# Two DMA queues for the gate/up pieces 9 to 27 of a gated cross-attention and FFN block

**Trace summary.** How to read it: one execution, slowest core, us unless ns; L and a number is a source line. 1 busy time by engine, 2 the same in 40 slices (tenths; PEclk the granted TensorE clock), 3 DMA queues, 4 the chain that set the end, 5 groups by cost and what they waited for, 6 DMA issues and landing times.

```text
span 154.3 us, 1995 instructions; the slowest of 8 cores (152.8 to 154.3 us)
## 1 busy us (share of the span) xinstructions
PE 94.1 (61%) x673; PEld 62.5 (40%) x673; DVE 89.8 (58%) x210; ACT 79.6 (52%) x118; POOL 4.5 (3%) x10
## 2 busy tenths in 40 slices
PE   0000698037999996566448655756476647676674
PEld 0000343035788884454336434544322112233253
DVE  0776898989489967447375365553654231243253
ACT  3077995556068766355454455535545243325453
POOL 1001008000000000000000000000000000000000
PEclk9999999955699999999999999999999999999999
DMA  5999999999999999999999999999999999999982
GB/s 171 260 278 308 341 327 331 319 357 350 312 359 357 297 342 348 329 338 350 342 357 333 342 346 338 329 321 350 319 314 310 342 357 332 350 329 331 331 285 82
DMA packets 8795, 49.44 MB, mean 320 GB/s; under 512 B 977, under 2 KB 1873, under 8 KB 3794
## 3 DMA queue, kind: packets, MB, share of 16 engines
q1 hardware_dynamic: 8786, 49.32, 96.1%
HBM read 48.80 MB, written 0.52 MB: 320 GB/s over the span
## 4 chain that ended last, share of the span: by engine, by line
DMA 58%; PE 20%; issue 10%; ACT 5%; DVE 5%; POOL 1%; POOLq 0%; DVEq 0%
DMA stage<-in_down 41%; DMA stage<-in_gate_up 17%; PE ps L293 11%; PE ps L263 6%; ACT w L340 3%; PE ps L315 2%; PE ps L273 1%; DVE x_row L573 1%; DVE stats L422 1%; ACT a_q L355 1%; ACT aT L360 1%; PE ps L252 1%; DVE gate L479 0%; ACT y_parts L376 0%; DVE y L580 0%
## 5 line engine op out<-in xcount | busy, mean ns | idle before, releaser
L293 PE MATMUL ps<-xT,w 128*128 128x256 f16 x448 | 54.5, 281 | 20.8 <-ACT w L340 19.9
L340 ACT CAST w<-stage 128x1024 f16<-128x1024 int32 (+5 forms) x53 | 45.7, 866 | 41.2 <-DMA stage<-in_down 21.8
L468 DVE CAST w<-stage 128x1024 f16<-128x1024 int32 (+5 forms) x53 | 30.7, 581 | 50.0 <-DMA stage<-in_down 25.2
L293 PEld LDWEIGHTS ps<-xT,w 128*128 128x128 f16 x448 | 43.7, 101 | 31.5 <-ACT w L340 13.1
L315 PE MATMUL ps<-w,hid 128*128 128x512 f16 (+1 forms) x112 | 23.8, 354 | 13.0 <-DVE w L468 11.8
L315 PEld LDWEIGHTS ps<-w,hid 128*128 128x128 f16 x112 | 9.7, 97 | 27.0 <-DVE w L468 18.1
L395 ACT ACTIVATE silu<-gate,gs_eff 128x128 f32<-128x128 f32 x28 | 9.7, 394 | 16.8 <-DVE gate L479 16.8
L323 ACT ACTIVATE stage<-stage,x_row,der 128x1024 f32<-128x1024 f32 x8 | 9.5, 1232 | 4.4 <-DMA stage<-in_ctx 4.4
L479 DVE TENSOR_REDUCE up<-ps 128x256 f32<-128x512 f32 x14 | 9.6, 685 | 2.6 <-PE ps L293 2.2
L252 PE MATMUL ps<-ident,a_q 128*128 128x128 f16 x8 | 1.0, 308 | 15.7 <-ACT a_q L355 15.7
L479 DVE TENSOR_REDUCE gate<-ps 128x256 f32<-128x512 f32 x14 | 9.5, 680 | 0.0
(11 more groups left out here) (69 smaller groups left out, 41.1 us busy)
## 6 DMA issues: line engine op xcount, KB each, us to landing
stage<-in_gate_up SPq DMA_DIRECT2D x28, 1024.0 KB, 24.1
stage<-in_down SPq DMA_DIRECT2D x7, 1024.0 KB, 27.4
stage<-in_ctx SPq DMA_DIRECT2D x4, 1024.0 KB, 12.6
stage<-in_down SPq DMA_DIRECT2D x5, 768.0 KB, 24.6
stage<-in_down SPq DMA_DIRECT2D x4, 384.0 KB, 18.0
stage<-in_down SPq DMA_DIRECT2D x4, 256.0 KB, 10.1
x_row<-in_x SPq DMA_DIRECT2D x1, 543.5 KB, 4.0
stage<-in_down SPq DMA_DIRECT2D x2, 192.0 KB, 10.2
```

Source lines behind the costliest of these rows:

```text
L293: mm = pe.matmul(ps[:, bank + a, j * 2 * P:(j + 1) * 2 * P], weights[:, a, k, :], xT[:, k, :, :].rearrange("p m c -> p (m c)"), start=(k = ...
L340: nc.scalar.copy(w16[:, ring_slot(p), mine], stage[:, (p + CTX_SLOTS) % STAGE, mine]).then_inc(act_cast, 1)
L468: V.tensor_copy(w16[:, ring_slot(p), mine], stage[:, (p + CTX_SLOTS) % STAGE, mine]).then_inc(dve_cast, 1)
```

**Starting point.**

| Quantity | Value |
|---|---|
| median of 3 runs | 155.82 us (155.76 to 156.5) |
| profiled execution, its own time | 155.66 us |
| its span, core 6 (the slowest) | 154.3 us |
| busy TensorE / VectorE / ScalarE | 94.1 / 89.8 / 79.6 us |
| bytes moved by DMA | 49.44 MB, mean 320 GB/s over the span |
| share of the 16 DMA engines taken by SyncE's queue (q1) | 96.1% |
| gate/up pieces: 28 loads, median from issue to landing | 24.1 us |

**Reference program.**

```python
x = x + tanh(g_xattn[0]) * xattn(layernorm(x), ctx_4096, ...)   # fake-quantized matmul, 1024 x 1024
# the FFN on layernorm(x): H = 1024, FF = 3584, weights int32 with values -1, 0, 1
gate_out = x_flat @ (gate_t * gate_s[:, None]).T
up_out = x_flat @ (up_t * up_s[:, None]).T
hidden = silu(gate_out) * up_out
out_flat = hidden @ (down_t * down_s[:, None]).T
x = x + tanh(g_ffn[0]) * out_flat
```

**Change tried.** For pieces 9 to 27 (`by_two`), SyncE loads partitions 0 to 63 only. ScalarE issues the load of partitions 64 to 127 on its own queue: after its cast of piece p it waits until both engines have cast piece p - 1, and then loads the upper rows of piece p + 8; after its cast of piece 2 it does so for pieces 9 and 10. Each half adds 16 to the piece's semaphore, and the casts of these pieces wait for 32. Pieces 0 to 8 and all down pieces are loaded as before.

```diff
+        def by_two(p):
+            return STAGE <= p < FT
+        def arrived(p):
+            return 32 if by_two(p) else 16
...
         def sync_program(sp):
...
-                sp.dma_start(stage[:, slot, 0:piece_words(p)], piece_source(p)).then_inc(piece_in[p], 16)
+                rows = slice(0, P // 2 if by_two(p) else P)
+                sp.dma_start(stage[rows, slot, 0:piece_words(p)], piece_source(p)[rows]).then_inc(piece_in[p], 16)
...
         def scalar_program(act):
...
-                act.wait_ge(piece_in[p], 16)
+                act.wait_ge(piece_in[p], arrived(p))
...
+            def load_upper_rows(p):
+                if by_two(p):
+                    act.wait_ge(act_cast, p - STAGE + 1)
+                    act.wait_ge(dve_cast, p - STAGE + 1)
+                    act.dma_start(stage[P // 2:, (p + CTX_SLOTS) % STAGE, :], piece_source(p)[P // 2:]).then_inc(
+                        piece_in[p], 16)
...
             for p in range(2, PIECES):
                 cast(p)
+                for q in ((p - 2, p - 1) if p == 2 else (p - 1,)):
+                    load_upper_rows(q + STAGE)
...
         def vector_program(dve):
...
-                dve.wait_ge(piece_in[p], 16)
+                dve.wait_ge(piece_in[p], arrived(p))
```

**Predicted.** Loads were taken to bound the kernel, with DMA engines always busy from 15 us on. No bytes less, none at a higher rate, plus about 0.1 us of ScalarE's delays gave 155.9 us, range 153.8 to 158.0 us.

**Effect.** New time over old: 1.112, so slower.

The changed kernel takes 176.07 us (median of 4 runs) against 156.01 us; the ratio is 1.112, 95% interval 1.107 to 1.117. It is slower by 11%, far outside the range forecast. Two of its four runs (177.58 and 178.44 us) fell in a slower state of the chip, so the ratio goes by the other two, 172.77 and 174.56 us. The profiled execution took 172.77 us, and its slowest core's span is 171.4 us against 154.3 us before: 17.1 us more.

A forecast was written before the change was run, and what follows sets the result against it.

The forecast's parts named there:

- the engines' rate would stay as it was: From 15 us on, busy DMA engines at 334 to 341 GB/s move the same bytes, none at a higher rate.
- way to slower: At 36 to 83.6 us, bad interleaving or half-size loads: 325 GB/s, 2.3 us more, 158.1 us; slower by over 0.5%: 0.30.
- The way to faster: Over 47.6 us, second queue fills engine gaps: 350 GB/s saves about 1.5 us, 154.3 us; faster by over 0.5%: 0.26.
- The order of arrival: Upper halves of pieces 9 to 11 go at about 37 us; pieces 7 and 8 late, TensorE loses a few us.
- ScalarE's issues hide: 19 issues on ScalarE at 0.328 us, 6.2 us in all, hide in its waits; about 0.1 us of delays.

**Why the prediction was wrong.**

**The step that failed is that the engines' rate would stay as it was.** The prediction said that a second queue moves the same bytes through the same engines, "no bytes less, none at a higher rate", and did not ask which partitions a load writes. While the split loads were in flight the DMA engines stayed fully busy, but the slowest core moved 281 GB/s instead of 341 (56 to 86 us). Over the 81.4 us in which the rate was low it had a mean of 266 GB/s; at 338 GB/s, the rate behind the split loads, these bytes take 64.2 us. This makes 17.2 us, and the slowest core's span grew by 17.1 us.

**The main cause is the destination: each load writes 64 neighbouring partitions, 0 to 63 or 64 to 127.** It was shown by taking the other parts of the change away. With the odd pieces whole on ScalarE's queue and the even ones whole on SyncE's, the kernel took 1.0025 times as long as before (0.9997 to 1.0053): two queues are not the cause. With the even partitions on one queue and the odd ones on the other it took 1.0039 times as long (1.0008 to 1.0070): 64 rows and 512 KB per load are not the cause. With both halves on SyncE's queue alone it took 1.176 times as long: the halves are slow without a second queue. And with the halves as destinations, but the source rows read in the order of the even/odd kernel, it took 1.127 times as long, at 253 against 336 GB/s: it is the writing side. In the changed kernel itself, when only lower halves (partitions 0 to 63) were left in SyncE's queue, it moved 209 GB/s with the engines fully busy; even partitions alone in that queue moved 307 GB/s in the even/odd kernel.

The Trainium skill, "SBUF — State Buffer", section "Door 1: The DMA port swizzle", gives a reason: the partition's number decides which of SBUF's 16 DMA ports a row goes through, partitions 0 to 63 reach only 8 of them, 64 to 127 the other 8, and it measured 196 GB/s for a 1 MiB load into 0 to 63. The 209 GB/s here are near that. By its table the even partitions reach all 16 ports, as the odd ones do, and the even/odd kernel's 336 GB/s agree with that. No run here shows the ports themselves, nor how the rows of each form were dealt to the 16 engines.

**How slow two halves are together was not foreseen by any row before.** The prediction's way to slower was a loss of rate from half-size loads or bad interleaving, priced at 325 GB/s, the rate of small down pieces, which are loads of all 128 partitions. This gave 158.1 us. A loss of rate did come, but from neither of the two causes named, which cost at most 0.7% in the two kernels above that isolate them. The price came from rows in which the costly thing, a narrow destination, did not occur. With both halves in flight the rate was 281 GB/s, above the 209 GB/s of lower halves alone; that on average some engines write one half while others write the other would explain it, but is not shown. The way to faster had a slip that changes nothing: from the 341 GB/s used for the way to slower, 350 GB/s over 47.6 us save 1.2 us and not 1.5 us.

**The order of arrival cost little, as forecast, but not for the reason given.** The prediction held that pieces 7 and 8 would land late, that TensorE would lose a few us, and that this would cost nothing in the end, because the later lower halves would then come faster than TensorE uses them. ScalarE's casts in the changed kernel show the delay (timeline: start us, us, operation, and in brackets the idle time before it and what ended it):
```profile
50.78 1.05 ACT L348 CAST w<-stage 128x1024 f16<-128x1024 int32 x1 [1.06 <-DMA stage<-in_gate_up]
...
59.48 1.05 ACT L348 CAST w<-stage 128x1024 f16<-128x1024 int32 x1 [6.08 <-DMA stage<-in_gate_up]
```
These are pieces 7 and 8: ScalarE waited 6.08 us for piece 8, which landed at 59.45 us instead of 47.99 us before. That such an order is nearly harmless is shown by the two kernels with two queues and loads over all partitions: they reorder as well, and lose 0.25% and 0.4%. But the later lower halves did not come faster. The two queues shared the engines half and half, and SyncE's half of a piece, behind its backlog of whole pieces, was the later one. In the changed kernel the lower halves of pieces 9 to 23 landed 3.7 us apart; even in the even/odd kernel SyncE's halves of pieces 9 to 24 landed 3.2 us apart, as the whole pieces did before. Only when ScalarE's queue had run empty did SyncE's last three halves close up, to 1.6 us apart in the even/odd kernel and 2.5 us in the changed one, where 0.52 MB in 2.5 us is again the low rate of lower halves alone.

**ScalarE's issues hide, as forecast, though they cost more.** One takes 0.472 us and not the 0.328 us of SyncE's before, 9.0 us in all instead of 6.2 us. It is the half load that costs more, and not ScalarE: SyncE's median with the halves was 0.465 us, and ScalarE's for whole pieces 0.334 us. In the even/odd kernel ScalarE issues 19 loads too, and the whole of its loss is 0.4%, 0.6 us of 158.69.

**What to carry to other kernels.**

A load into SBUF should span the partitions: share out whole pieces, or cut a piece into every second partition, but not into partitions 0 to 63 and 64 to 127. A cut along the words of a piece, with all 128 partitions in each part, was not tried here. If two loads count on one semaphore, a time to landing does not say which of them it was. A DMA share of 1.0 says that the engines are occupied, not that they move bytes at their rate; read GB/s beside it, in the stretch where the change acts. A second queue of loads is no gain where the first one keeps the engines busy: here whole pieces on two queues came out at 1.0025 times the time of one.

**What the runs showed of the hardware.**

- The same 64 rows of 8 KB, from the same source rows and on the same queues, moved at 336 GB/s into every second partition and at 253 GB/s into neighbouring ones (slowest cores; 334 to 336 and 253 to 298 GB/s over the eight).
- On the slowest cores, alternating halves on one queue were slower (232 GB/s) than on two (281 GB/s, and 253 GB/s with the other source rows), though single cores overlap (230 to 288 on one queue, 253 to 312 on two). Lower halves alone were the slowest: 209 GB/s, and 210 GB/s with the other source rows. The Trainium skill, "DMA: Bandwidth & Descriptors", section "Rules for kernel authors", says of two transfers to disjoint partition halves not to bother, as they serialize. The runs agree that nothing is won (1.112 and 1.176 times the time before), but 281 GB/s with both halves in flight is more than the 209 GB/s of one, so here they did not serialize wholly.
- With two queues the engines divided themselves 51.1% to 50.5% in the changed kernel, and 51.1% to 48.1% with whole pieces, though SyncE's queue held more work.
